# The last FFN's tile loop written out, its output product a tile later and its rows transposed a tile sooner, with a destination column for each tile and 71 tiles

**Trace summary.** One profiled execution on the slowest core, in us unless ns is written; L12 is line 12 of the kernel. 1 busy time (PEld: TensorE's weight loads), 2 busy tenths in 40 slices (PEclk: granted clock), 3 DMA queues, 4 the chain that ended last, 5 costly groups with the idle time before them and its releaser, 6 DMA issues.

```text
span 955.1 us, 20481 instructions
## 1 busy us (share of the span) xinstructions
PE 766.8 (80%) x6289; PEld 524.1 (55%) x6290; DVE 606.6 (64%) x2074; ACT 410.1 (43%) x990; POOL 365.8 (38%) x484
## 2 busy tenths in 40 slices
PE   5898888745989814799989999999998887898980
PEld 2565566532455402566666766666776654555550
DVE  4578777854655533667778787878777646443446
ACT  3366555431111223355545555555554433343334
POOL 2344443434233056720444544440303064544450
PEclk9899888866999956699999999999999999999995
DMA  9999000001999525558665757575563022222118
GB/s 208 315 395 388 16 12 12 12 23 33 344 343 344 168 62 143 134 160 243 184 175 141 188 143 183 144 182 145 147 161 102 22 63 61 71 65 58 54 45 264
DMA packets 117517, 142.09 MB, mean 149 GB/s; under 512 B 11155, under 2 KB 75801, under 8 KB 117175
## 3 DMA queue, kind: packets, MB, share of 16 engines
q1 hardware_dynamic: 107830, 123.60, 44.6%
q0 software_dynamic: 8448, 16.86, 6.2%
q10 hardware_dynamic: 1152, 0.52, 0.2%
HBM read 72.42 MB, written 44.89 MB: 123 GB/s over the span
## 4 chain that ended last, share of the span: by engine, by line
PE 55%; DVE 18%; issue 9%; ACT 8%; DMA 5%; POOL 3%; ACTq 0%; DVEq 0%; POOLq 0%; SPq 0%
PE banks L1989 7%; PE banks L1850 5%; PE bank L1764 4%; PE bank L2003 4%; PE bank L1891 3%; DMA sb_S<-sb_mT 3%; POOL sb_R L648 3%; PE bank L1876 3%; PE bank L1632 2%; PE banks L1852 2%; DVE sb_mx L1311 2%; DVE sb_hT L1177 2%; PE bank L1878 2%; ACT sb_gT L808 2%; PE bank L1877 2%
## 5 line engine op out<-in xcount | busy, mean ns | idle before, releaser
L1311 DVE TENSOR_REDUCE sb_mx<-banks 128x3 f32<-128x384 f32 x256 | 139.4, 556 | 79.2 <-PE banks L1852 75.9
L879 ACT ACTIVATE sb_PT<-bank 128x384 f32<-128x384 f32 x256 | 122.9, 490 | 133.9 <-PE bank L1878 131.6
L1850 PE MATMUL banks<-sb_S 120*128 120x256 f32 x512 | 128.7, 335 | 12.1 <-DMA sb_S<-parts 7.5
L1876 PE MATMUL bank<-sb_S 122*128 122x256 f32 x256 | 103.8, 405 | 13.6 <-DMA sb_S<-sb_mT 9.8
L648 POOL DMA_INDIRECT sb_R<-slots_out,sb_gidx x96 | 97.0, 1010 | 34.0 <-issue 26.8
L665 POOL DMA_INDIRECT rows_in<-sb_xg,sb_srow x64 | 62.9, 983 | 92.6 <-DVEq L1404 75.2
L686 POOL DMA_INDIRECT rows_out<-sb_yd,sb_dest x72 | 70.0, 972 | 72.9 <-ACT sb_yd L928 37.9
L1850 PEld LDWEIGHTS banks<-sb_S 120*128 120x128 f32 x512 | 82.5, 202 | 27.2 <-issue 13.1
L1989 PE MATMUL banks<-sb_w1d,sb_xdT 128*128 x144 | 81.2, 647 | 0.8 <-ACT sb_xdT L918 0.8
L1852 PE MATMUL banks<-sb_maskq,sb_identb 128*128 128x256 bf16 x256 | 75.2, 294 | 0.0
L1878 PE MATMUL bank<-sb_maskk,sb_identb 128*128 128x256 bf16 x256 | 73.7, 288 | 0.0
(11 more groups left out here) (324 smaller groups left out, 1687.8 us busy)
## 6 DMA issues: line engine op xcount, KB each, us to landing
sb_S<-sb_RR SPq DMA_DIRECT2D x60, 384.0 KB
rows_in<-sb_zrow SPq DMA_DIRECT2D x8, 2080.0 KB, 24.1
sb_w1r<-w SPq DMA_DIRECT2D x32, 512.0 KB, 6.0
sb_w2r<-w SPq DMA_DIRECT2D x32, 512.0 KB, 7.5
sb_S<-parts SPq DMA_DIRECT2D x128, 96.0 KB
parts<-sb_qkh SPq DMA_DIRECT2D x32, 256.0 KB
sb_xd<-rows_in SPq DMA_DIRECT2D x72, 65.0 KB, 1.8
parts<-sb_qkl SPq DMA_DIRECT2D x16, 256.0 KB
```

The source lines that it names most:

```text
L879: act.activation(PT[:, i % 2, n, :], bank[4 + n % 2][:, P:512], ACT.Exp, scale=SCORE_SCALE).then_inc(s_exp, 1)
L1311: dve.tensor_reduce(m[:, n // GB, n % GB], bank[n % GB][:].rearrange("p (c n) -> p c n", c=4)[:, 1:4, :], AX.X, ALU.max).then_inc(s_maxr, 1)
L1850: pe.matmul(bank[b][:, c * 2 * P:(c + 1) * 2 * P], SQ[0:KM, 2 * r + h, n0:n0 + P], keys, start=(c == 0), stop=False, skip_group_check=True)
L1876: pe.matmul(bk[:, 0:2 * P], k1, q, start=True, stop=False, skip_group_check=True)
```

**Starting point.**

| | before |
|---|---|
| median of 3 runs | 958.62 us (957.22 to 959.76) |
| the profiled execution | 956.9 us, its span 955.1 us |
| PE busy | 766.8 us (80%) |
| DVE busy | 606.6 us (64%) |
| ACT busy | 410.1 us (43%) |
| POOL busy | 365.8 us (38%) |
| chain that ended last, by engine | PE 55%, DVE 18%, issue 9%, ACT 8%, DMA 5%, POOL 3% |
| hidden products L1989, whole kernel | 144 instructions, 81.2 us busy |
| granted TensorE clock, 830 to 850 us / 850 to 870 us | 1.00 / 0.91 |
| PE busy in these two stretches | 17.32 / 17.85 of 20 us |

**Reference program.**

```python
flat = x.reshape(-1, C)                       # 4096 x 128
weights, ids = top_k(flat @ Wr.T, 2)          # 2 of 8 experts for each token
weights = softmax(weights)
h = einsum('nc,efc->nef', flat, W1)           # 128 -> 2 x 256, by expert
act = h[..., :F] * silu(h[..., F:])
expert_outputs = einsum('nef,ecf->nec', act, W2)   # 256 -> 128
out = sum of the two chosen experts' outputs, weighted
x = x + out
```

**Patch.** The laps and the hardware loops of TensorE, VectorE, ScalarE and GpSimd in the last FFN are written out tile by tile; SyncE keeps its loops. In step t TensorE now does `d_turn(t)`, the read of the expert's number for tile t + 2, `d_hidden(t + 2)`, `d_in(t + 4)`, `d_out(t - 1)`, and then the routing step that falls to t. ScalarE does Silu of t + 2, the copy of t + 4's transposed rows, the routing step, the output copy of t - 1. VectorE computes the destination before it multiplies. `dest` has a column for each tile, so no column is used twice and VectorE does not wait for GpSimd's or ScalarE's use of one; GpSimd's `stands_alone` increment before each scatter is gone. The 8 scatters of the last group's rows go after every second tile from tile 11 on. The number of tiles is 71 in place of 72.

```diff
...
-ND1 = NTOK * K1 // P + E1
-ND1 = (ND1 + 7) // 8 * 8
-LAP1 = 8
+ND1 = NTOK * K1 // P + E1 - 1
+ND1_PAD = ND1 + 1
 NQ1 = 4
 EARLY = 40
 BY_HAND = 2
 READY = 5
 NRS = 3
-AMONG = 32
...
+            for q in range(ND1 % NQ1):
+                tile_after(ND1 // NQ1 * NQ1 + q, q)
 
 
             out_t = out.rearrange("(t p) d -> p t d", p=P)
             rows_t = rows1_out.rearrange("(t p k) d -> p t (k d)", p=P, k=K1)
             for q in range(NQ1):
-                sp.wait_ge(s_put[q], put_from[q] + 16 * (ND1 // NQ1))
+                sp.wait_ge(s_put[q], put_from[q] + 16 * len(range(q, ND1, NQ1)))
...
-            def tile_out(t, q):
+            def tile_out(t):
                 pool.wait_ge(s_dest, t + 1)
                 pool.wait_ge(s_yd, t + 1)
-                stands_alone(pool)
                 pool.indirect_dma_start(
-                    out=rows1_out[:, :], out_offset=bass.IndirectOffsetOnAxis(ap=dest[:, q:q + 1], axis=0),
-                    in_=yd[:, q % NQ1, :], in_offset=None, bounds_check=NPLACE - 1, oob_is_err=False).then_inc(s_put[q % NQ1], 16)
+                    out=rows1_out[:, :], out_offset=bass.IndirectOffsetOnAxis(ap=dest[:, t:t + 1], axis=0),
+                    in_=yd[:, t % NQ1, :], in_offset=None, bounds_check=NPLACE - 1, oob_is_err=False).then_inc(s_put[t % NQ1], 16)
 
             power4(last)
-            for t in range(AMONG):
-                if 0 <= t - ROUTED < GT * K1:
-                    if t == ROUTED:
-                        pool.wait_ge(s_row1, NG)
-                        pool.wait_ge(s_place, NG)
-                    scatter_rows(last.par, (t - ROUTED) // K1, (t - ROUTED) % K1)
-                tile_out(t, t % LAP1)
-            with pool.Fori(AMONG // LAP1, ND1 // LAP1) as lap:
-                for q in range(LAP1):
-                    tile_out(lap * LAP1 + q, q)
+            for t in range(ND1):
+                if t == ROUTED:
+                    pool.wait_ge(s_row1, NG)
+                    pool.wait_ge(s_place, NG)
+                n, odd = divmod(t - ROUTED, 2)
+                if 0 <= n < GT * K1 and not odd:
+                    scatter_rows(last.par, n // K1, n % K1)
+                tile_out(t)
...
-            def d_out(t, p, q, wait):
+            def d_out(t, p):
                 act.wait_ge(s_ydp, t + 1)
-                if wait is not None:
-                    act.wait_ge(s_put[q], put_from[q] + 16 * wait)
-                act.activation(yd[:, q], bank[6 + p][:, 0:P], ACT.Copy).then_inc(s_yd, 1)
+                if t >= NQ1:
+                    act.wait_ge(s_put[t % NQ1], put_from[t % NQ1] + 16 * (t // NQ1))
+                act.activation(yd[:, t % NQ1], bank[6 + p][:, 0:P], ACT.Copy).then_inc(s_yd, 1)
 
             among = {0: attended_in, 7: router_in}
-
-            def lap_of(lap, wait, left=ND1):
-                for q in range(NQ1):
-                    t, p = lap * NQ1 + q, q % 2
-                    if q + AHEAD < left:
-                        d_silu(t + AHEAD, p)
-                    if q + AHEAD + 1 < left:
-                        d_in(t + AHEAD + 1, 1 - p)
-                    if isinstance(t, int) and t in among:
-                        among[t](last)
-                    d_out(t, p, q, wait)
...
-            lap_of(0, None)
-            for lap in range(1, AMONG // NQ1):
-                lap_of(lap, lap)
-            with act.Fori(AMONG // NQ1, ND1 // NQ1 - 1) as lap:
-                lap_of(lap, lap)
-            lap_of(ND1 // NQ1 - 1, ND1 // NQ1 - 1, left=NQ1)
+            d_in(3, 1)
+            for t in range(ND1 + 1):
+                if t + AHEAD < ND1:
+                    d_silu(t + AHEAD, t % 2)
+                if t + AHEAD + 2 < ND1:
+                    d_in(t + AHEAD + 2, t % 2)
+                if t in among:
+                    among[t](last)
+                if t:
+                    d_out(t - 1, (t - 1) % 2)
...
-            def d_dest(t, q, lap):
-                dve.wait_ge(s_xs[q % NQ1], 16 * (lap * (LAP1 // NQ1) + q // NQ1 + 1))
-                if q >= LAP1 or not isinstance(lap, int) or lap:
-
-                    dve.wait_ge(s_yd, t - LAP1 + NQ1 + 1)
-                dve.scalar_tensor_tensor(dest[:, q % LAP1:q % LAP1 + 1], xd[:, q % NQ1, P + 1:PX], tl[:, 0, bass.ds(t, 1)],
-                                         xd[:, q % NQ1, P:P + 1], ALU.not_equal, ALU.add).then_inc(s_dest, 1)
-
-            def lap_of(lap, left=ND1):
-                for q in range(LAP1):
-                    t = lap * LAP1 + q
-                    d_turn(t, q % 2)
-                    if q + AHEAD < left:
-                        d_act(t + AHEAD, q % 2)
-                    if q + AHEAD + 1 < left:
-                        d_dest(t + AHEAD + 1, q + AHEAD + 1, lap)
-                    if isinstance(t, int) and t in among:
-                        among[t](last)
+            def d_dest(t):
+                dve.wait_ge(s_xs[t % NQ1], 16 * (t // NQ1 + 1))
+                dve.scalar_tensor_tensor(dest[:, t:t + 1], xd[:, t % NQ1, P + 1:PX], tl[:, 0, t:t + 1],
+                                         xd[:, t % NQ1, P:P + 1], ALU.not_equal, ALU.add).then_inc(s_dest, 1)
 
             among = {1: output_sums, 2: output_moments, 5: output_norm, 8: choose1, 9: count1, 10: place1, 11: tiles_left, 12: places_left,
                      13: late_list, 14: late_names}
             divide(last, ND // 2 - 1)
             for t in range(AHEAD + 1):
-                d_dest(t, t, 0)
+                d_dest(t)
             d_act(0, 0)
             d_act(1, 1)
-            for lap in range(AMONG // LAP1):
-                lap_of(lap)
-            with dve.Fori(AMONG // LAP1, ND1 // LAP1 - 1) as lap:
-                lap_of(lap)
-            lap_of(ND1 // LAP1 - 1, left=LAP1)
+            for t in range(ND1):
+                d_turn(t, t % 2)
+                if t + AHEAD + 1 < ND1:
+                    d_dest(t + AHEAD + 1)
+                if t + AHEAD < ND1:
+                    d_act(t + AHEAD, t % 2)
+                if t in among:
+                    among[t](last)
...
-            def d_out(t, p, e, first):
+            def d_out(t, p, e):
                 pe.wait_ge(s_acT, t + 1)
-                if not first:
+                if t >= 2:
...
-            def lap_of(lap, first=False, left=ND1):
-                base = lap * LAP1
-                experts = [expert(base + q) for q in range(AHEAD + 1)]
-                for q in range(LAP1):
-                    t, p = base + q, q % 2
-                    if isinstance(t, int) and t in among:
-                        among[t](last)
-                    d_turn(t, p)
-                    if q + AHEAD < left:
-                        d_hidden(t + AHEAD, p, experts[q + AHEAD])
-                    if q + AHEAD + 1 < left:
-                        d_in(t + AHEAD + 1, (q + AHEAD + 1) % NQ1, lap * (LAP1 // NQ1) + (q + AHEAD + 1) // NQ1)
-                        if q + 1 < LAP1:
-                            experts.append(expert(t + AHEAD + 1))
-                    d_out(t, p, experts[q], first and q < 2)
-
             among = {0: attended_in, 1: output1, 7: router_in, 8: logits1, 10: earlier1}
             values(last, ND - 1)
-            d_in(0, 0, 0)
-            d_in(1, 1, 0)
-            d_hidden(0, 0, expert(0))
+            d_in(0)
+            d_in(1)
+            experts = deque([expert(0)])
+            d_hidden(0, 0, experts[-1])
             turn_values(last, ND // 2 - 1)
-            d_in(2, 2, 0)
-            d_hidden(1, 1, expert(1))
-            lap_of(0, first=True)
-            for lap in range(1, AMONG // LAP1):
-                lap_of(lap)
-            pe.wait_ge(s_tiles, 2)
-            with pe.Fori(AMONG // LAP1, ND1 // LAP1 - 1) as lap:
-                lap_of(lap)
-            lap_of(ND1 // LAP1 - 1, left=LAP1)
+            d_in(2)
+            experts.append(expert(1))
+            d_hidden(1, 1, experts[-1])
+            d_in(3)
+            for t in range(ND1 + 1):
+                if t < ND1:
+                    d_turn(t, t % 2)
+                if t + AHEAD < ND1:
+                    if t + AHEAD == EARLY:
+                        pe.wait_ge(s_tiles, 2)
+                    experts.append(expert(t + AHEAD))
+                    d_hidden(t + AHEAD, t % 2, experts[-1])
+                if t + AHEAD + 2 < ND1:
+                    d_in(t + AHEAD + 2)
+                if t:
+                    d_out(t - 1, (t - 1) % 2, experts.popleft())
+                if t in among:
+                    among[t](last)
 
 
 
 def constants():
 
-    cst = np.zeros((P, 2 * P + E0 + ND1 + 3 * NT), np.float32)
+    cst = np.zeros((P, 2 * P + E0 + ND1_PAD + 3 * NT), np.float32)
     cst[:, 0:P] = np.eye(P)
     cst[:, P:2 * P] = np.triu(np.ones((P, P)), 1)
     cst[:, 2 * P:2 * P + E0] = np.arange(E0)
     cst[:, 2 * P + E0:2 * P + E0 + ND1] = np.arange(ND1)
-    cst[:, 2 * P + E0 + ND1:2 * P + E0 + ND1 + NT] = np.arange(NT) * P
```

(16 more changed lines are left out.)

**Forecast.** A loop through ScalarE's copy, not TensorE's work, was taken to set the tile period. Gaps -10, period -8, one tile -1.7, output product -4, router stages and clock about -4: together -28 us, so 931 us, between 918 and 948.

**Effect.** Change in run time: -3.7%.

| | before | after |
|---|---|---|
| median | 956.99 us (948.72 to 959.76, 10 runs) | 920.61 us (918.11 to 922.39, 10 runs) |
| ratio of after to before | | 0.9633, 95% interval 0.9607 to 0.9660 |
| profiled execution, its span | 956.9 us, 955.1 us | 917.66 us, 915.8 us |
| PE busy | 766.8 us (80%) | 747.0 us (82%) |
| chain that ended last: PE / issue / DMA | 55% / 9% / 5% | 58% / 6% / 8% |

The kernel became 35 us faster (956.99 x 0.0367). The two profiled executions differ by more, 39.3 us of span, and nearly all of that lies in the tile loop: from the weight load of tile 0's first transposes to that of the last tile's it is 159.3 us before (769.42 to 928.68) and 120.1 us after (767.63 to 887.75). The loop starts 1.8 us sooner, and the work behind it takes 1.6 us more.

The account below looks back on a forecast made before the run.

Parts of the forecast that it names:

- The lap gaps: At lap boundaries three expert numbers are read at once and TensorE stands 10.9 us before the transposes; removing this gives -10 us.
- The loop through ScalarE's copy: Hidden product, Silu, copy, next hidden product set 1.85 us a tile; transposing sooner gives 1.71 over 56 tiles, -8 us.
- The exposed read: Expert number read between transposes and hidden product: 0.5 to 0.7 us of TensorE's queue, perhaps 0.1 to 0.15 exposed.
- the feared way to the other side: Expert number's read wholly exposed, 0.5 us in each of 71 tiles: +35 against -20, 974 us; held unlikely, slower 0.05.
- The output product a tile later: In the tile loop it no longer waits for its copied operand, which costs 5.1 us, mostly while VectorE routes: -4 us.
- The router steps and the clock: Router stages placed behind the tile's work, and the halved clock after two of the gaps: about -4 us together.
- One tile fewer: The tile loop runs one tile fewer: -1.7 us.
- The work behind the last tile: The tail behind the last tile stays as it is.

**Why the prediction was right.**

The forecast was 931 us with a range of 918 to 948; the time is 920.6 us. Direction and mechanisms held, the gain was undersized: 28 us against 35.

The main cause is that TensorE, which bounds the last FFN, stopped standing idle: a tile takes 1.63 us in place of 1.85, and nothing is added at every eighth. In the profiled executions the tile loop took 159.3 us before and 120.1 us after. Two parts make the gain. With the laps written out but every old order inside a tile kept, and 71 tiles, the kernel took 937.2 us, 19.9 us less than before. The new orders inside a tile then bring another 15.2 us. Each figure is known to some 4 us.

- **The lap gaps, forecast as -10 us, were undersized.** The forecast took the 10.9 us of idle time that the profile puts before the transposes as "issue", from 790 to 930 us. The written-out loop with the old order measured 19.9 us less, about 18 without the saved tile. The length of laps shows where it lies. Eight tiles took 16.8 to 17.0 us in the hardware loop, 18.4 where the clock fell, 15.9 to 16.1 us with TensorE's loop written out and its batch of reads kept, and 14.8 us without laps. From tile 15 on the profiled execution is 18.1 us shorter (119.3 to 101.2). An estimate from these lengths is 1.85 us for the tile saved, 8.4 for seven batches of reads at 1.2, 3.6 for four laps of the hardware loop at 0.9, and 3.0 for two stretches at half clock at 1.5: 16.9 us together. The forecast had the clock in another term. It also left out 1.2 us before the same transposes that the profile credits to a wait for VectorE's product. The kernel with the old order also had the other engines' loops written out, a destination column for each tile and the new spacing of scatters. These were not tried alone, and the estimate leaves little for them.
- **What made a gap.** Three reads of experts' numbers in a row. Adding three idle reads at every eighth tile of the kernel after cost 12.8 us, 1.6 us a batch. The hardware loop itself cost less: written out on TensorE alone, in the kernel before, it saved 3.4 us, and the gap at a lap went from 2.14 to 1.30 us.
- **The loop through ScalarE's copy, forecast as -8 us.** The forecast said that the copy of the transposed rows stands between one hidden product and the next and sets 1.85 us a tile, and that transposing a tile sooner frees it. Putting the transpose back alone gave a period of 1.85 us again and 931.4 us, 11.5 us more. The mechanism was right, the size too small, because the new period was taken as 1.70 to 1.75 us. It is 1.63 us, near the 1.58 us that one unhindered tile of before had shown.
- **The exposed read, forecast as 0.1 to 0.15 us a tile, is the step that failed.** At most some 0.05 us of it shows: the hidden product's weights load 0.22 us after the transposes', with the read between them, and 0.17 us in the unhindered tile of before, without it. A read that nothing covers takes some 0.6 us, and a second read in every tile cost 0.31 us (940.6 us). So one read is covered by work that TensorE's queue has already taken in, with some 0.3 us of room. For the same reason the feared way to the other side, every read wholly exposed and 974 us, did not come.
- The Trainium skill, Advanced Engine Details and Errata, Sequencer Loop, says that a sequencer pushes engine instructions into a queue and executes control instructions itself. The trace agrees: one read of 0.6 us between two products leaves hardly a gap, three in a row lengthen the two steps beside them by 1.7 to 1.8 us.
- **The output product a tile later, forecast as -4 us.** Put back alone it cost 6.5 us. In the profiled executions the first 15 tiles, where VectorE also routes the last group of tokens, took 6.3 us more, and the steady period was 1.72 us. The second part was not forecast. Since these are single profiled executions, they add up to more than the medians do (6.3 + 55 x 0.08 = 10.7 us; the spans differ by 10.3 us).
- **The router steps and the clock, forecast as -4 us together.** The tile loop of before has three stretches of some 3.4 us at 1.2 GHz (granted clock 0.50), and the loop after has none: it was 1.00 throughout from 770 to 890 us. A lap with such a stretch took 18.4 us in place of 16.9, so the clock alone is worth about 1.5 us a stretch, 4.5 us, an estimate. The loop with the old order had none behind its first microsecond either, so this lies in the 19.9 us above. The router steps were not tried alone. The first 15 tiles took 38.4 us with every old order, and 36.6 us with only the output product put back, so the router steps are worth no more than about 1.8 us there, VectorE's order and the earlier transpose included.
- **One tile fewer, forecast as -1.7 us**, is one period of 1.6 to 1.85 us; it was not tried alone. The work behind the last tile was forecast to stay; it grew a little: 26.4 us from the last transposes to the end before, 28.1 us after, and 27.0 us with the output product back in its own tile's step, so the later product takes 1 us of it.

**What to carry to other kernels.**

- A TensorE that is busy 87 to 89% can still be bound by a loop through another engine, where a product waits for a copy that itself waits for the product before. Look for a tile that ran with its input already there: here one took 1.58 us among tiles of 1.85, and that told what prefetching a tile sooner would give.
- Count a stop by the length of the iteration that holds it, not by the idle time of the group behind it; the second gave 10.9 us where doing away with the laps brought about 18, slower clock included.
- Spread reads of registers, one to a tile, where products are queued around them; a batch at the start of a lap is exposed even in written-out code.

**What the runs showed of the hardware.**

- A read of a table entry into a register of TensorE's queue takes some 0.6 us when nothing covers it: behind three idle reads the hidden product's load came 0.77 to 0.85 us after the transposes', with the tile's own read between them, in place of 0.22. One between the transposes and the product that uses it is all but free in a tile of 1.63 us, a second costs 0.31 us.
- A hardware loop on TensorE with its run-time addresses cost 0.9 us a lap more than the same lap written out. The Trainium skill, Advanced Engine Details and Errata, Control Flow Timing, gives about 108 ns for a compare-and-branch; the runs show the whole of a lap's extra work and not the branch apart, so the rest of the 0.9 us has no shown cause.
- Behind two of the gaps of before (2.14 us, and 1.38 us at 813.47) the transposes took 0.68 to 0.69 us in place of 0.43, at 1.2 GHz; behind another, of 2.06 us at 882.90, they took 0.43. So the length of the gap before it does not tell whether the clock falls. It fell once without a lap's gap, at 796.43 behind waits of 1.02 and 0.78 us for VectorE.
- A kernel whose output product waits for VectorE's copy of the same tile, though the copy ends 0.3 to 0.4 us before the array needs it, took 1.72 us a tile in place of 1.63.
